# Routing weights of two mixture layers sent through DRAM, and weight loads issued in two later places

## The chip, the core and the metric

The kernel runs on one core of a Trainium2 chip. Five engines work side by side and meet only at semaphores: TensorE (PE) multiplies matrices into PSUM, VectorE (DVE) and ScalarE (ACT) read PSUM and SBUF, GpSimd (POOL) does small work, SyncE (SP) issues DMAs. The metric is the device time of one execution in microseconds, a median over runs.

## The reference

Eight residual layers act in turn on `x`, 32 sequences of 256 tokens with 128 features. Before each the tokens are normalised. The second and the fourth layer are the same mixture of eight experts, of which each token uses two; these are the layers that change:

```python
def _L0_ffn_ref(x, gate_w, w1, b1, w2, b2, w3, b3, sw1, sw2, sw3):
    xt = x.reshape(-1, D)                                  # 8192 x 128
    scores = softmax(xt @ gate_w.T)                        # 8 experts
    top_vals, idx = jax.lax.top_k(scores, 2)
    weights = take_along_axis(scores, idx, axis=1)
    xs = xt[:, None, :] * weights[:, :, None]
    for e in range(8):
        mask = idx == e
        h  = silu(xs @ w1[e].T + b1[e])
        x2 = h @ w2[e].T + b2[e]
        x3 = xs @ w3[e].T + b3[e]
        y += sum(x2 * x3 * mask[:, :, None], axis=1)
    z = silu(xt @ sw1.T) * (xt @ sw2.T) @ sw3.T            # shared expert, 2 x 128 wide
    return y + z
```

All experts are computed for all tokens; a token's input is scaled by its score for the expert (zero if the expert wasn't picked), and the mask takes out what the biases leave of the others.

## The kernel before

`build` holds `x` in SBUF for the whole program, as 64 tiles of 128 tokens, with mean and standard deviation per token. A stage named `load` reads `x` in four parts on SP's queue and the constants and all weights of all layers on ACT's queue (L2623 to L2626); ACT waits for all of them, and DVE takes the statistics of `x` meanwhile. Then each layer follows a small stage `finish_stats` (L170) that turns the statistics into mean and inverse deviation. Each stage ends with a barrier of all engines (L80): nothing of the next starts before every engine has issued all its instructions of this one, SP too.

A top-2 layer, `top2_ffn`, has three stages: `gate` normalises, transposes all tokens into `xT_all` and computes the logits; `softmax8` with `top2` ranks them on DVE and leaves the routing weights `g_all` (zero where not picked) and the mask `picked_all`, tokens on partitions; the third stage is a loop of 16 iterations over 512 tokens (two sequences). There features lie on partitions and tokens along the free dimension, so a token's weight has to stand in every partition. PE does that: for each expert four transposes of a broadcast column of `g` give `GB` (L815), four bf16 matmuls of `picked` give `MB` (L816), eight small matmuls per expert and iteration. DVE multiplies the tokens by `GB` into `xs` (L914); PE expands `xs` with `w3` into `X` (L828) and with `w1` into `H` (L837); ACT applies SILU with the bias (L899) and copies the mask to SBUF (L884); PE contracts with `w2` into the same `H` bank (L842); DVE forms `t1 = (X + b3) * mask` (`third`, L921) and `y = (H + b2) * t1` (`second`, L930), and adds it to `ysum` (L951). Steps 0 and 1 of the ten are the two halves of the shared expert, with `sw2` and `sw1`. At the end of an iteration PE adds the shared part (L865) and `ysum` (L870) into the bank `Y`, and DVE adds `Y` to `x` and takes new statistics (`residual`, L153 and L156).

The order on each engine is the order of the code; nothing reorders it. Semaphores count up: `now` waits for this iteration's count, `last` for the previous one's.

Of the kernel before, what the change touches and what calls it, by code (L numbers as in the profile page):

```python
# [13 lines left out]
F32 = mybir.dt.float32  # L14
# [155 lines left out]
def finish_stats(sh, name):  # L170

    nc = sh.nc
    with Stage(nc, name) as st:
# [3 lines left out]
        with nc.Block() as block:  # L177
            s, mean, rstd = sh.stats, sh.mean[:, 0:sh.tiles], sh.rstd[:, 0:sh.tiles]

# [542 lines left out]
def top2_ffn(sh, w, name):  # L722
# [5 lines left out]
    nc, NE, NS = sh.nc, 8, sh.seqs  # L728
    with ExitStack() as ctx:
# [3 lines left out]
        picked_all = keep("picked_all", [P, sh.tiles, NE])  # L733
        gate(sh, name + "_gate", w["B_gateT"], g_all, xT_all)

        def top2(st):

            half = sh.tiles // 2
            better, equal = st.sb("better", [P, half, NE, NE]), st.sb("equal", [P, half, NE, NE])
            rank = st.sb("rank", [P, half, NE])  # L740

            def run(vec, c):
                for b in range(2):
# [9 lines left out]
                    picked = picked_all[:, b * half:(b + 1) * half, :]  # L753
                    c.link(vec.tensor_scalar(picked, rank[:], 1.5, None, ALU.is_lt))
                    c.link(vec.tensor_tensor(g, g, picked, ALU.mult))
# [4 lines left out]
        N2 = 2 * T  # L760
        with Stage(nc, name) as st:
            g, picked = st.sb("g", [P, 4, NE]), st.sb("picked", [P, 4, NE], BF16)
            identb, touch = st.sb("identb", [P, P], BF16), st.sb("touch", [P, 1])
            xs, picked_f = st.sb("xs", [P, 4, N2]), st.sb("picked_f", [P, 2, N2])
            h, hz = st.sb("h", [P, 2, N2]), st.sb("hz", [P, 2, N2])
            t1, y, ysum = st.sb("t1", [P, 2, N2]), st.sb("y", [P, 2, N2]), st.sb("ysum", [P, N2])
            GB, MB, Y = (st.ps(n, 512) for n in ("g_ps", "picked_ps", "y_ps"))
            H = [st.ps("h0_ps", 512), st.ps("h1_ps", 512)]
            X = [st.ps("x0_ps", 512), st.ps("x1_ps", 512)]
            ch = st.chain()  # L770
            ready = st.semaphore("ready", 1)
            staged = st.semaphore("staged", 1)


            STEPS, SH = NE + 2, 2
            spread = st.semaphore("spread", NE, True)
            picked_sb, scaled = st.semaphore("picked_sb", NE, True), st.semaphore("scaled", NE, True)
            x_ps, h_ps = st.semaphore("x_ps", STEPS), st.semaphore("h_ps", STEPS)
            act_done = st.semaphore("act_done", STEPS, True)
            down, d_taken = st.semaphore("down", NE, True), st.semaphore("d_taken", NE, True)  # L780
            x_taken = st.semaphore("x_taken", STEPS, True)
            total = st.semaphore("total", 1)
            out_ps, out_read = st.semaphore("out_ps", 1, True), st.semaphore("out_read", 1, True)

            with nc.Block() as block:

                @block.gpsimd
                def _(pool):
                    pool.memset(touch[:], 0.0)
                    pool.tensor_copy(identb[:], sh.c("ident")).then_inc(ready.sem, 1)  # L790
                    st.give_credits(pool)
                    with pool.Fori(0, NS // 2) as i:
                        pool.wait_ge(spread.sem, spread.last(i))
                        pool.tensor_copy(g[:], g_all[:, bass.ds(4 * i, 4), :])
                        pool.tensor_copy(picked[:], picked_all[:, bass.ds(4 * i, 4), :]).then_inc(staged.sem, 1)

                @block.tensor
                def _(pe):
                    pe.wait_ge(ready.sem, 1)
                    with pe.Fori(0, NS // 2) as i:  # L800
                        xT = xT_all[:, bass.ds(i * N2, N2)]

                        def prev(sig, m, n):

                            if m > 0:
                                pe.wait_ge(sig.sem, sig.now(i, m))
                            else:
                                pe.wait_ge(sig.sem, sig.last(i, m + n))

                        def spread_expert(e):  # L810
                            prev(scaled, e, NE)
                            prev(picked_sb, e, NE)
                            for k in range(4):
                                c = slice(128 * k, 128 * k + 128)
                                pe.transpose(GB[:, c], g[:, k, e:e + 1].broadcast_to([P, P]), sh.c("ident"))  # L815
                                ins = pe.matmul(MB[:, c], picked[:, k, e:e + 1].broadcast_to([P, P]), identb[:],  # L816
                                                start=True, stop=True)
                            ins.then_inc(spread.sem, 1)

                        def source(n):  # L820
                            return xs[:, n % 4, :] if n >= SH else xT

                        def expand_x(n):
                            if n >= SH:
                                pe.wait_ge(scaled.sem, scaled.now(i, n - SH + 1))
                            prev(x_taken, n - 1, STEPS)
                            a = w["B_w3T"][:, 128 * (n - SH):128 * (n - SH) + 128] if n >= SH else w["B_sw2T"][:, 128 * n:128 * n + 128]
                            pe.matmul(X[n % 2][:], a, source(n), start=True, stop=True).then_inc(x_ps.sem, 1)  # L828

                        def expand_h(n):  # L830

                            if n in (2, 3):
                                pe.wait_ge(act_done.sem, act_done.now(i, n - 1))
                            else:
                                prev(d_taken, n - 3, STEPS)
                            a = w["B_w1T"][:, 128 * (n - SH):128 * (n - SH) + 128] if n >= SH else w["B_sw1T"][:, 128 * n:128 * n + 128]
                            pe.matmul(H[n % 2][:], a, source(n), start=True, stop=True).then_inc(h_ps.sem, 1)  # L837

                        def contract(n):
                            e = n - SH  # L840
                            pe.wait_ge(act_done.sem, act_done.now(i, n + 1))
                            pe.matmul(H[n % 2][:], w["B_w2T"][:, 128 * e:128 * e + 128], h[:, n % 2, :],  # L842
                                      start=True, stop=True).then_inc(down.sem, 1)

                        for n in range(SH):
                            expand_x(n)
                            expand_h(n)
                            if n == 0:
                                pe.wait_ge(staged.sem, staged.now(i))
                                spread_expert(0)  # L850
                        for n in range(STEPS):
                            if n >= SH:
                                contract(n)
                            if n + 2 < STEPS:
                                expand_x(n + 2)
                                if n + 1 < NE:
                                    spread_expert(n + 1)
# [1817 lines left out]
```

## Time and profile before

| | us |
|---|---|
| median of 3 runs (5891.5 to 5900.9) | 5891.85 |
| the profiled execution: its time | 5878.81 |
| its span | 5877.1 |
| PE busy in the span | 5129.0 (87%) |
| DVE busy | 3379.6 (58%) |
| ACT busy | 2019.4 (34%) |
| POOL busy | 542.5 (9%) |

The eight layers follow one another with barriers between them, so a share over the whole span says little of one layer. The first top-2 loop lies at 788 to 1355 us, the second at 1741 to 2306. A row of the timeline has the start, how long it ran, the engine, the line, what was written from what, and the number of pieces; a float32 product of 128x512 is shown as two pieces whose ends overlap the next start, so the distance between starts is what a piece costs PE.

### The profile page before, as it was taken

What the parts mean: (1) busy time and instruction counts of PE and PEld (TensorE: products, weight loads), DVE (VectorE), ACT (ScalarE), POOL (GpSimd) and SP (SyncE); (2) the same over time, 40 slices, a digit from 0 to 9 for tenths busy, and PEclk for the clock granted to TensorE, in tenths of its full rate; (3) what the DMA queues carried; (4) which work ended last, traced back from release to release, by engine and by line L of the source; (5) the groups of instructions that cost most, each with busy time, mean ns of one, the idle gap of its engine ahead of it and who ended that gap; (6) DMA issues with size and microseconds to landing.
All of it is one profiled execution on the core that took longest, in us unless ns stands there. A gap on an engine that the chain in (4) does not pass through costs nothing. (4 is left out here: it accounts for less than half of the span.)

```text
span 5877.1 us, 155368 instructions
## 1 busy us (share of the span) xinstructions
PE 5129.0 (87%) x62368; PEld 3462.7 (59%) x62368; DVE 3379.6 (58%) x6442; ACT 2019.4 (34%) x3732; POOL 542.5 (9%) x548
## 2 busy tenths in 40 slices
PE   5999879998969999999999997997877877766997
PEld 2555545455655555888888876775444444435776
DVE  4565566667866665555555544443566666654443
ACT  2444423335633333444444432222222222222222
POOL 2444300001210000000000000000111111110000
PEclk9999879999979999999999988998999899986999
DMA  3000000000000000000000000000000000000001
GB/s 103 0 0 0 0 0 0 0 0 1 0 0 0 0 0 0 0 0 0 0 0 0 0 0 0 0 0 17 19 19 18 15 21 19 19 15 0 0 0 29
DMA packets 38247, 43.53 MB, mean 7 GB/s; under 512 B 6736, under 2 KB 34608, under 8 KB 37552
## 3 DMA queue, kind: packets, MB, share of 16 engines
q1 hardware_dynamic: 32080, 27.90, 1.9%
q10 hardware_dynamic: 5856, 10.77, 0.6%
q8 instruction: 283, 4.64, 0.3%
q14 instruction: 28, 0.23, 0.0%
HBM read 14.96 MB, written 4.19 MB: 3 GB/s over the span
## 5 line engine op out<-in xcount | busy, mean ns | idle before, releaser
L1461 DVE SCALAR_TENSOR_TENSOR large_f<-large_qk_ps,large_e 128x512 f32<-128x512 f32 x257 | 177.8, 692 | 437.5 <-ACT large_e L1421 437.5
L1308 PE MATMUL large_o_ps<-large_v,large_A 128*128 128x65 f32 x3072 | 395.7, 279 | 4.1
L1308 PEld LDWEIGHTS large_o_ps<-large_v,large_A 128*128 128x128 f32 x3072 | 362.2, 192 | 38.2 <-issue 10.8
L496 ACT ACTIVATE latent_probs<-latent_ring 128x1024 f32<-128x1024 f32 x192 | 186.1, 1021 | 222.1 <-PE latent_ring L383 222.1
L1472 DVE TENSOR_TENSOR large_A<-large_scores,large_mask 128x768 f32<-128x768 f32 x256 | 242.9, 949 | 7.3 <-PE large_scores L1308 7.3
L581 DVE TENSOR_REDUCE latent_part<-latent_ring 128x8 f32<-128x1024 f32 x132 | 154.9, 1215 | 148.3 <-PE latent_ring L359 148.3
L1308 PE MATMUL large_scores<-large_f 64*128 64x256 f32 (+1 forms) x2048 | 238.3, 350 | 0.0
L1930 PE MATMUL delta_wide_bank<-delta_xT,delta_wtap 128*128 128x512 f32 x408 | 219.3, 672 | 15.8 <-DVE delta_outs L2320 13.0
L1308 PEld LDWEIGHTS large_scores<-large_f 64*128 64x128 f32 x2048 | 181.5, 186 | 85.9 <-issue 74.2
L1419 ACT ACTIVATE large_neg<-large_qk_ps 128x512 f32<-128x512 f32 x257 | 153.4, 597 | 217.5 <-PE large_qk_ps L1308 217.5
L1430 ACT COPY large_yT<-large_yT_ps 128x256 f32<-128x256 f32 x256 | 95.3, 372 | 357.0 <-PE large_yT_ps L1369 357.0
L1638 PE MATMUL ffn_f_h_ps<-ffn_f_xin,F_w 128*128 128x128 f32 x1024 | 150.7, 292 | 27.4 <-DVE ffn_f_selp L1721 26.6
L539 POOL TENSOR_SCALAR_AFFINE_SELECT latent_probs<-latent_probs 128x1024 f32<-128x1024 f32 x128 | 142.3, 1135 | 348.3 <-ACT latent_probs L496 346.1
L1638 PE MATMUL ffn_h_h_ps<-ffn_h_xin,F_w 128*128 128x128 f32 x1024 | 149.4, 291 | 27.4 <-DVE ffn_h_selp L1721 26.6
L1421 ACT ACTIVATE large_e<-large_neg 128x512 f32<-128x512 f32 x257 | 161.8, 630 | 8.1
L914 DVE TENSOR_TENSOR ffn_b_xs<-ffn_b_xT_all,ffn_b_g_ps 128x512 f32<-128x512 f32 x128 | 88.1, 688 | 131.1 <-PE ffn_b_picked_ps L816 131.1
L914 DVE TENSOR_TENSOR ffn_d_xs<-ffn_d_xT_all,ffn_d_g_ps 128x512 f32<-128x512 f32 x128 | 88.1, 688 | 128.9 <-PE ffn_d_picked_ps L816 128.9
L1915 POOL MEMSET delta_half<- 128x32 f32 x1 | 0.1, 124 | 1718.5 <-POOLq L80 1718.5
L1308 PE MATMUL large_qk_ps<-large_xT,large_wqp 128*128 128x256 f32 x514 | 156.6, 386 | 1.6 <-DVE large_f L1461 1.2
L405 PEld LDWEIGHTS latent_out_ps<-latent_probs,latent_v_pad 128*32 128x32 f32 x3072 | 95.8, 109 | 102.4 <-POOL latent_probs L539 76.1
L884 ACT COPY ffn_b_picked_f<-ffn_b_picked_ps 128x512 f32<-128x512 f32 x128 | 74.9, 585 | 235.5 <-DVE ffn_b_t L921 215.9
L884 ACT COPY ffn_d_picked_f<-ffn_d_picked_ps 128x512 f32<-128x512 f32 x128 | 74.9, 585 | 233.5 <-DVE ffn_d_t L921 215.9
(487 smaller groups left out, 12323.9 us busy)
## 6 DMA issues: line engine op xcount, KB each, us to landing
delta_prod<-delta_v_f SPq DMA_DIRECT2D x272, 70.0 KB
F_w<-F_w_dram ACTq DMA_DIRECT2D x2, 2048.0 KB, 20.0
out_dram<-x SPq DMA_DIRECT2D x1, 4096.0 KB, 15.9
consts<-const_dram ACTq DMA_DIRECT2D x1, 514.5 KB, 3.5
B_w1T<-B_w1T_dram ACTq DMA_DIRECT2D x1, 512.0 KB, 8.4
B_w3T<-B_w3T_dram ACTq DMA_DIRECT2D x1, 512.0 KB, 10.0
B_w2T<-B_w2T_dram ACTq DMA_DIRECT2D x1, 512.0 KB, 11.8
E_wqT<-E_wqT_dram ACTq DMA_DIRECT2D x1, 512.0 KB, 13.4
```

Of the source, the lines that this page charges most:

```text
L496: act.activation(probs[u][:, 8 * p:8 * p + 8, :], pair(T_SLOT[u][p]), ACT.Exp, scale=SCALE).then_inc(expd.sem, 1)
L539: pool.affine_select(at, at, [[0, 8], [1, P]], ALU.is_ge, 0.0, base=0, channel_multiplier=-1).then_inc(masked.sem, 1)
L581: ins = vec.tensor_reduce(out, pair(S_SLOT[u][p]).rearrange("p (j r) t -> p j r t", r=4), AX.X, ALU.max)
L884: act.copy(picked_f[:, e % 2, :], MB[:]).then_inc(picked_sb.sem, 1)
L914: vec.tensor_tensor(xs[:, (e + SH) % 4, :], xT, GB[:], ALU.mult).then_inc(scaled.sem, 1)
L1308: return pe.matmul(out, lhsT, rhs, start=start, stop=stop, **k)
L1419: act.activation(neg[:, p % 2, :], QK[:], ACT.Relu, scale=-1.0).then_inc(neg_ready.sem, 1)
L1421: act.activation(e[:, p % 2, :], neg[:, p % 2, :], ACT.Exp, scale=-1.0).then_inc(elu_in.sem, 1)
L1461: vec.scalar_tensor_tensor(f[:, p % 2, :], QK[:], 0.0, e[:, p % 2, :], ALU.max, ALU.add).then_inc(f_ready.sem, 1)
L1472: vec.tensor_tensor(A[:, p % 2].rearrange("p a (b t) -> p a b t", b=3), S[:, 1024 * (p % 2):1024 * (p % 2) + 1024].rearrange("p (a b t) -> ...
L1638: ins = pe.matmul(H[e % 2][:, P * m:P * m + P], w["F_w1"][:, w0:w0 + P], xin[:, :, e, :], start=True, stop=True)
L1930: return pe.matmul(out, lhsT, rhs, start=start, stop=stop, skip_group_check=True)
```

## The change

The routing weights no longer go through PE. After the ranking, DVE writes `signed = g + picked - 1`: the weight itself where the expert was picked, -1 where it was not. Four transposes per layer put it on (expert, tile) rows, ACT copies them to `gT`, and SP stores `gT` into a DRAM tensor `route` (256 KB). For each iteration SP loads 8 rows of 512 weights from it into all 128 partitions of one of two buffers `gB` (2.10 MB written per load). DVE scales with `max(gB, 0) * x` and masks with `(gB >= 0) * t1`. ACT now reads `X` and adds `b3` (`third`), DVE's mask is an operation of its own, `w2` products have banks of their own (`Z`), and the shared expert's four expansions of an iteration are issued at the end of the one before. Two iterations stand in the loop's body, the last two behind it. POOL leaves the loop.

Of the weights, only the six of layer 0 are loaded in `load`. 34 further transfers are issued by SP in the first `finish_stats` and waited for in the second; the three of the `F` layer are issued in the fifth and waited for in the sixth, into the space of the `A`, `B` and `C` weights.

On PE, one expert's step in the third stage of the first top-2 layer, before (rows L815 and L816 stand four times each in turn, of which two are shown):

```order
L842 MATMUL ffn_b_h_ps<-ffn_b_h,B_w2T 128x512 [waits ffn_b_act_done]
L825 REGISTER_ALU
L828 MATMUL ffn_b_x_ps<-ffn_b_xs,B_w3T 128x512 [waits ffn_b_x_taken,ffn_b_scaled]
L815 MATMUL ffn_b_g_ps<-consts,ffn_b_g 128x128 [waits ffn_b_picked_sb,ffn_b_scaled]
L816 MATMUL ffn_b_picked_ps<-ffn_b_identb,ffn_b_picked 128x128
L815 MATMUL ffn_b_g_ps<-consts,ffn_b_g 128x128
...
L837 MATMUL ffn_b_h_ps<-ffn_b_xs,B_w1T 128x512 [waits ffn_b_d_taken]
```

and now:

```order
L845 REGISTER_ALU
L847 MATMUL ffn_b_z_ps<-ffn_b_h,weights_in_turn 128x512 [waits ffn_b_d_taken,ffn_b_act_done]
L834 REGISTER_ALU
L840 MATMUL ffn_b_x_ps<-ffn_b_xs,weights_in_turn 128x512 [waits ffn_b_t1_done,ffn_b_scaled]
L842 MATMUL ffn_b_h_ps<-ffn_b_xs,weights_in_turn 128x512 [waits ffn_b_act_done]
```

The eight spreading matmuls between the `w3` and the `w1` product are gone, and three products follow one another; the `w3` product waits for ACT (`t1_done`) where it waited for DVE.

On DVE, one expert's step of the same loop before (`ffn_b_g_ps` is the spread weight, `ffn_b_t` is `t1`):

```order
L928 REGISTER_ALU [waits ffn_b_down]
L930 SCALAR_TENSOR_TENSOR ffn_b_y<-ffn_b_h_ps,B_b2T,ffn_b_t 128x512 [waits ffn_b_x_taken]
L913 REGISTER_ALU
L914 TENSOR_TENSOR ffn_b_xs<-ffn_b_xT_all,ffn_b_g_ps 128x512 [waits ffn_b_spread]
L919 REGISTER_ALU
L921 SCALAR_TENSOR_TENSOR ffn_b_t<-ffn_b_x_ps,B_b3T,ffn_b_picked_f 128x512 [waits ffn_b_picked_sb,ffn_b_x_ps]
L951 TENSOR_TENSOR ffn_b_ysum<-ffn_b_ysum,ffn_b_y 128x512 [waits ffn_b_vector_chain,ffn_b_d_taken]
```

and now (`ffn_b_gB` is the loaded weight):

```order
L940 REGISTER_ALU
L941 SCALAR_TENSOR_TENSOR ffn_b_t<-ffn_b_gB,ffn_b_t 128x512 [waits ffn_b_t1_done]
L947 SCALAR_TENSOR_TENSOR ffn_b_t<-ffn_b_z_ps,weights_in_turn,ffn_b_t 128x512 [waits ffn_b_masked,ffn_b_down]
L790 REGISTER_ALU
L932 SCALAR_TENSOR_TENSOR ffn_b_xs<-ffn_b_gB,ffn_b_xT_all 128x512 [waits ffn_b_h_ps]
L971 TENSOR_TENSOR ffn_b_ysum<-ffn_b_ysum,ffn_b_t 128x512 [waits ffn_b_vector_chain,ffn_b_d_taken]
```

Both have four operations per expert; the one that read `X` from PSUM and the mask now reads `gB` and `t1` from SBUF.

On SP, from the program's start, before (the delta layer follows at once):

```order
L2616 UNCONDITIONAL_BRANCH
L2619 DMA x<-x_dram 128x16x128 x4
L2615 UNCONDITIONAL_BRANCH
L1876 UNCONDITIONAL_BRANCH
L1887 DMA delta_prod<-delta_v_f 32x2x280 x48
L1849 UNCONDITIONAL_BRANCH
```

and now:

```order
L2666 DMA x<-x_dram 128x16x128 x4
L181 UNCONDITIONAL_BRANCH
L2643 DMA weights_in_turn<-B_gateT_dram 128x8
L2643 DMA weights_in_turn<-B_w1T_dram 128x1024
...
L2643 DMA G_wo<-G_wo_dram 128x128
L177 UNCONDITIONAL_BRANCH
L181 UNCONDITIONAL_BRANCH
```

Between the load of `x` and the next barrier SP issues 34 transfers; its wait for them stands after a later barrier.

The diff, cut to its core:

```diff
-def finish_stats(sh, name):
+def finish_stats(sh, name, on_sync=None):
...
+            if on_sync:
+                block.sync(on_sync)
...
+        signed = keep("signed", [P, NB, NE, TL])
+        route = nc.dram_tensor(f"{name}_route", [NB, NE, TL * P], F32, kind="Internal").ap()
...
+                    for n in range(NB // 2):
+                        t = slice(n * TL, n * TL + TL)
+                        ins = vec.scalar_tensor_tensor(signed[:, b * (NB // 2) + n].rearrange("p e t -> p t e"), picked[:, t, :], -1.0, g[:, t, :], ALU.add, ALU.add)
...
+                @block.sync
+                def _(sync):
+                    sync.wait_ge(gT_sb.sem, 1)
+                    sync.dma_start(route.rearrange("n e (t s) -> (e t) n s", s=P), gT[:]).then_inc(stored.sem, 16)
+                    sync.wait_ge(stored.sem, 16)
+                    for n in range(NI):
+                        if n >= 2:
+                            sync.wait_ge(masked.sem, masked.now(n - 2))
+                        t = 4 * n
+                        src = route[t // TL, :, t % TL * P:t % TL * P + N2]
+                        sync.dma_start(gB[n % 2][:], src.unsqueeze(0).broadcast_to([P, NE, N2])).then_inc(gB_in[n % 2].sem, 16)
...
-                                pe.transpose(GB[:, c], g[:, k, e:e + 1].broadcast_to([P, P]), sh.c("ident"))
-                                ins = pe.matmul(MB[:, c], picked[:, k, e:e + 1].broadcast_to([P, P]), identb[:],
...
+                    def one(i, s, last=False):                          # PE
+                        n = 2 * i + s
+                        expand(n, 2)
+                        expand(n, 3)
+                        for e in range(NE):
+                            if e == NE - 1:
+                                add_shared(n)
+                            contract(n, e)
+                            if e + 4 < STEPS:
+                                expand(n, e + 4)
+                        if not last:
+                            expand(n + 1, 0)
+                            expand(n + 1, 1)
+                        add_experts(n)
...
-                            act.copy(picked_f[:, e % 2, :], MB[:]).then_inc(picked_sb.sem, 1)
+                        act.activation(t1[:, e % 4, :], X[k % 2][:], ACT.Identity, bias=w["B_b3T"][:, e:e + 1]).then_inc(t1_done.sem, 1)
...
-                            vec.tensor_tensor(xs[:, (e + SH) % 4, :], xT, GB[:], ALU.mult).then_inc(scaled.sem, 1)
+                        vec.scalar_tensor_tensor(xs[:, e % 4, :], gB[s][:, e, :], 0.0, tokens(n), ALU.max, ALU.mult).then_inc(scaled.sem, 1)
...
+                        vec.scalar_tensor_tensor(t1[:, e % 4, :], gB[s][:, e, :], 0.0, t1[:, e % 4, :], ALU.is_ge, ALU.mult).then_inc(masked.sem, 1)
...
+                        for e in range(NE):                             # DVE
+                            if e + 1 < NE:
+                                mask(n, s, e + 1)
+                            second(n, e)
+                            if e + 4 < NE:
+                                scale(i, s, e + 4)
...
+        second = [k for k in weights_in if k[0] in "BCEG"]
+        def fetch_second(sync):
+            for k in second:
+                sync.dma_start(w[k], weights_in[k]).then_inc(second_sb, 16)
...
-            finish_stats(sh, f"norm{n}")
+            finish_stats(sh, f"norm{n}", {0: fetch_second, 1: wait_second, 4: fetch_late, 5: wait_late}.get(n))
```

## Rows read from the trace of the kernel before

**Rows 1.** windows, both top-2 loops: busy us by engine, PEclk, DMA, GB/s

```profile
793.00:1348.50 555.50, 535.35 (x2273) 277.50 (x2272) 373.74 (x615) 194.36 (x318) 5.44 (x30) 1.00 0.00 0
1746.00:2300.00 554.00, 534.22 (x2280) 277.94 (x2279) 374.31 (x616) 194.62 (x318) 5.45 (x30) 1.00 0.00 0
```

**Rows 2.** timeline, one expert on PE: start us, us, engine, line, tiles, pieces

```profile
942.32 1.02 PE L828 MATMUL ffn_b_x_ps<-ffn_b_xs,B_w3T 128*128 128x512 f32 x2
...
943.18 0.27 PE L815 MATMUL ffn_b_g_ps<-consts,ffn_b_g 128*128 128x128 f32 x1
...
943.85 1.08 PE L837 MATMUL ffn_b_h_ps<-ffn_b_xs,B_w1T 128*128 128x512 f32 x2
...
944.76 1.02 PE L842 MATMUL ffn_b_h_ps<-ffn_b_h,B_w2T 128*128 128x512 f32 x2
...
945.62 1.02 PE L828 MATMUL ffn_b_x_ps<-ffn_b_xs,B_w3T 128*128 128x512 f32 x2
```

**Rows 3.** timeline, the edge between two iterations on PE; brackets: idle before, releaser

```profile
962.77 1.95 PE L865 MATMUL ffn_b_y_ps<-B_sw3T,ffn_b_hz 128*128 128x128 f32 x16
965.46 1.16 PE L870 MATMUL ffn_b_y_ps<-consts,ffn_b_ysum 128*128 128x128 f32 x8 [0.74 <-DVE ffn_b_ysum L951]
```

**Rows 4.** final sums by tile, both layers: ns min/median/max, first to last start

```profile
L870 PE MATMUL ffn_b_y_ps<-consts,ffn_b_ysum x128: 274/275/378, 825.2 to 1352.0; 128*128 128x128 f32 x128
L870 PE MATMUL ffn_d_y_ps<-consts,ffn_d_ysum x128: 274/275/378, 1778.0 to 2303.0; 128*128 128x128 f32 x128
```

**Rows 5.** timeline of DVE: one residual pair, then four operations in a row

```profile
966.80 0.42 DVE L153 TENSOR_TENSOR x<-x,ffn_b_y_ps 128x256 f32 x1 [1.39 <-PE ffn_b_y_ps L870]
...
968.37 0.52 DVE L156 BATCH_NORM_STATS2 stats<-x  x2
...
992.30 0.69 DVE L914 TENSOR_TENSOR ffn_b_xs<-ffn_b_xT_all,ffn_b_g_ps 128x512 f32<-128x512 f32 x1 [0.69 <-PE ffn_b_picked_ps L816]
992.90 0.74 DVE L921 SCALAR_TENSOR_TENSOR ffn_b_t<-ffn_b_x_ps,B_b3T,ffn_b_picked_f 128x512 f32<-128x512 f32 x1
993.57 0.68 DVE L951 TENSOR_TENSOR ffn_b_ysum<-ffn_b_ysum,ffn_b_y 128x512 f32<-128x512 f32 x1
994.17 0.75 DVE L930 SCALAR_TENSOR_TENSOR ffn_b_y<-ffn_b_h_ps,B_b2T,ffn_b_t 128x512 f32<-128x512 f32 x1
```

**Rows 6.** groups by shape, DVE and ACT: count, busy us, mean ns, idle before

```profile
L2302 DVE SCALAR_TENSOR_TENSOR delta_nkq<-delta_kT,delta_betaB 128x512 f32<-128x512 f32 x17 | 11.8, 693 | 0.6
L899 ACT ACTIVATE ffn_b_h<-ffn_b_h_ps,B_b1T 128x512 f32<-128x512 f32 x128 | 88.5, 692 | 26.9 <-PE ffn_b_h_ps L837 26.9
```

**Rows 7.** timeline, start of the first top-2 loop's stage

```profile
787.88 0.10 POOL L789 MEMSET ffn_b_touch<- 128x1 f32 x1 [33.23 <-SPq L785]
...
793.77 0.69 DVE L914 TENSOR_TENSOR ffn_b_xs<-ffn_b_xT_all,ffn_b_g_ps 128x512 f32<-128x512 f32 x1 [6.83 <-PE ffn_b_picked_ps L816]
```

**Rows 8.** DMA, 0 to 60 us: packets, MB, share; KB, us to landing

```profile
q1 hardware_dynamic: 2112, 4.19, 23.2%
...
consts<-const_dram ACTq DMA_DIRECT2D x1, 514.5 KB, 3.5
```

**Rows 9.** windows, the slowest 2 us of the load phase

```profile
28.00:30.00 2.00, 0.00 (x0) 0.00 (x0) 0.00 (x0) 0.00 (x0) 0.00 (x0) 1.00 0.93 190
```

**Rows 10.** windows, PE's first work after the ranking stage

```profile
788.50:793.40 4.90, 4.84 (x12) 2.42 (x13) 0.00 (x0) 1.97 (x3) 0.36 (x2) 0.50 0.00 0
```

**Rows 11.** timeline, the load phase and the first normalisation

```profile
24.56 3.19 DVE L2636 BATCH_NORM_STATS2 stats<-x 128x6 f32<-128x128 f32 x16 [1.38 <-DMA x<-x_dram]
...
42.56 0.45 ACTq L2625 DMA_DIRECT2D G_wo<-G_wo_dram  x1
...
48.70 0.27 DVE L183 TENSOR_TENSOR mean<-stats 128x64 f32<-128x64 f32 x1 [20.95 <-PEq L80]
...
51.76 0.50 PEld L281 LDWEIGHTS latent_front_ps<-A_wuqT,A_wdq 32*128 32x128 f32 x2 [51.76 <-issue]
```

**Rows 12.** SP's issues of the delta layer, by tile: ns min/median/max

```profile
L1887 SPq DMA_DIRECT2D delta_prod<-delta_v_f x272: 585/597/2172, 4045.3 to 5224.9; - x136
```

More of the change, by code:

```diff
@@ L756, in top2 @@
+                    c.link(ins)
             return run
         softmax8(sh, name + "_top2", g_all, top2)
[L760 removed]
         with Stage(nc, name) as st:
[L762 to L769, printed above, removed]
[L770 to L785 removed]
@@ new lines, in top2_ffn, with ago, iterations @@
+            out_ps, out_read = st.semaphore("out_ps", 1), st.semaphore("out_read", 1, True)
+            def ago(eng, sig, n, m):
+                eng.wait_ge(sig.sem, sig.now(n, m) if m > 0 else sig.last(n, m + sig.per))
+            def iterations(eng, one):
+                if NI > 2:
+                    with eng.Fori(0, NI // 2 - 1) as i:
+                        for s in range(2):
+                            one(i, s)
+                one(NI // 2 - 1, 0)
+                one(NI // 2 - 1, 1, True)
@@ L903, in _ @@
+                    act.wait_ge(ready.sem, 1)
+                    act.activation(touch[:], touch[:], ACT.Silu)
+                    act.wait_ge(gT_ps.sem, 1)
+                    act.copy(gT[:].rearrange("r n t -> r (n t)"), Y[0:rows, 0:NB * P]).then_inc(gT_sb.sem, 1)
+                    for k in range(SH):
+                        shared_gate(0, k)
+                    iterations(act, one)
                 @block.vector
@@ L941, in _, with front, one @@
+                    def front(i, s):
+                        for e in range(2):
+                            scale(i, s, e)
+                        for k in range(SH):
+                            shared(2 * i + s, k)
+                    def one(i, s, last=False):
+                        n = 2 * i + s
+                        c.restart()
+                        for e in range(2, 4):
+                            scale(i, s, e)
+                        mask(n, s, 0)
                         for e in range(NE):
-                            second(e)
@@ L955, in _ @@
                                     ins.then_inc(total.sem, 1)
-                        vec.wait_ge(out_ps.sem, out_ps.now(i))
-                        for s in range(2):
-                            residual(sh, vec, c, 2 * i + s, Y[:, T * s:T * s + T].rearrange("p (a b) -> p a b", a=2), out_read if s else None)
+                        if not last:
+                            front(i + s, 1 - s)
+                        vec.wait_ge(out_ps.sem, out_ps.now(n))
+                        for q in range(2):
+                            residual(sh, vec, c, 2 * n + q, Y[:, T * q:T * q + T].rearrange("p (a b) -> p a b", a=2), out_read if q else None)
+                    front(0, 0)
+                    iterations(vec, one)
 def top2_ffn_first(sh, w):
```

258 lines of the change are left out of this document (122 added, 136 removed).

## Prediction

> **What bounds the kernel now.** I read the stretch table first. In the first top-2 loop PE is busy 535.35 of 555.50 us at the full granted clock, DVE 373.74 and ACT 194.36; the second layer repeats it [rows 1]. So the timeline of one expert comes next, on PE, to see whether PE is full or only waits with work in hand. Its starts are 942.32 (the `w3` product), 943.18 (the first spreading matmul), 943.85 (`w1`), 944.76 (`w2`), 945.62 (the next `w3`) [rows 2]: 0.86, 0.67, 0.91 and 0.86 us, each starting as the last one's columns end, 3.30 us with no hole. A 128x512 product therefore costs 0.86 us of PE, and spreading one expert's weights and mask costs 0.67 plus 0.05 of the following 0.91. PE sets the pace there, and eight such spreads go.
>
> Then the edge of an iteration: 16 pieces of the shared down-product from 962.77, a wait of 0.74 us for DVE's last sum, 8 pieces from 965.46 that span 1.16 [rows 3]. This final sum starts at 825.2 in the first of the 16 iterations and its last piece at 1352.0, in the other layer at 1778.0 and 2303.0 [rows 4]. The last piece starts about 0.85 after its group, so an iteration takes (1352.0 - 0.85 - 825.2) / 15 = 35.06 us and 34.94 us; I use 35.0.
>
> **The loop, new.** PE keeps 28 products of 128x512 per iteration (10 `w3`/`sw2`, 10 `w1`/`sw1`, 8 `w2`): 28 x 0.86 = 24.1 us. The shared down-product is 16 pieces, (1.95 - 0.28) / 15 = 0.11 apart, 1.8 us; the final sum 8 x (1.16 - 0.28) / 7 = 1.0 us [rows 3]. That is 26.9 us of PE. The 64 spreading matmuls (8 x 0.72 = 5.8 us) are gone; the other 2.3 us of the 35.0 are waits at the edge. I let them go too, for this reason: PE now runs the next iteration's four shared products (3.4 us) between the last `w2` product and the final sum. What is late there is `w2` done (1.02 after its start), DVE's `second` 0.75 and add 0.69, about 2.7 us with the handovers, 1.8 after the product's columns are through, so 3.4 us cover it.
>
> Does DVE keep up? Four DVE operations in a row start at 992.30, 992.90, 993.57, 994.17: 0.60 for a multiply, 0.66 for an operation with a scalar, 0.60 for an add; one pair of residuals takes 966.80 to 968.89 [rows 5]. An operation of the new kind (`scale`, `mask`: two SBUF operands, a constant) has a nearest row of 693 ns [rows 6], against 0.74 to 0.75 us with a scalar column [rows 5], so 0.60 to 0.66 between starts. Per iteration: 16 x 0.63 + 8 x 0.66 + 7 x 0.60 + 4 late adds that wait 0.12 for `second` + 2 x 0.60 + 2.1 = 23.4 us under 26.9. In the tight part (the experts that still scale ahead) it is 0.63 + 0.66 + 0.63 + 0.60 = 2.5 us against PE's 3 x 0.86 = 2.58. ACT has 18 operations of at most 0.69 [rows 6], 12.4 us. What an operation waits for also lies far enough back: `w2` of expert e is three products (2.6 us) after its `w1`, while the SILU takes 0.69. So I take 26.9, with 26.3 below (if the products run nearer 0.84) and the second rival's 29 above.
>
> Per layer that is 15 x (35.0 - 26.9) = 121.5 us. The last iteration has no following shared products (-3.4) and shows the wait of 1.8 instead: 1.6 more.
>
> **The start of each layer, new and on the path.** The stage begins at 787.88, and DVE's first scaling comes at 793.77 [rows 7]. New in front of it: four transposes, ACT's copy, the store of 256 KB, the wait for it, and the first 2.10 MB load. The copy, I estimate, ends 2.8 us after the stage begins: four transposes and ACT's table load run side by side, then some 0.6 us for the copy. For the store the nearest row is `consts`, 514.5 KB landed in 3.5 us [rows 8]; I take 3.5, bounds 2 and 6. For the load: queue 1 moved 2112 packets of 1984 bytes in 23.2% of 16 engines x 60 us, 105 ns each [rows 8], so 64 packets of 2 KB per engine take 6.7 us; at the slowest stretch of the load phase, 190 GB/s [rows 9], 11.0. I take 9 with start and completion. The first scaling then starts at about 787.9 + 2.8 + 3.5 + 9 = 803.2, 9.4 us later. From there to the first final sum it was 31.4 us (825.2 - 793.8); now two scalings and a multiply (1.9), 24 products (20.6), 1.8, four shared products (3.4): 27.7, and 1.2 for the clock, 28.9. Net 6.9 later. Four more DVE operations per layer in the ranking stage, about 0.3 each: 1.2. Together 8.1 us lost per layer, bounds 4 and 20.
>
> The clock term: after the long idle of the ranking stage PE's first 4.90 us were granted 0.50, the lower level of 1.2 GHz [rows 10]. PE now works some 7 us and idles some 7 again before the loads land. If it restarts low, 4.9 us at half speed lose 2.4; if not, nothing; I take the middle. The Trainium skill (TensorE: Matmul & The Clock Gate, Part 1) says the throttled state is the default, to which an idle engine returns, and activity releases it; by that rule the whole 2.4 falls due and the sum is 2.4 us worse over both layers.
>
> A layer gains 121.5 + 1.6 - 8.1 = 115, both 230 us.
>
> **The later loads (n = 2 and on)** I cost at nothing. Each may start when the eighth mask of iteration n-2 is done, about 3 us before that iteration's sums end, and is needed one iteration later: some 28 us for a transfer of 7 to 11. If that cover went, the iteration would be as long as the transfer. SP has nothing else queued in this loop.
>
> **The weights at the program's start.** Now `x` is through DVE's statistics at 24.56 + 3.19 = 27.75, and DVE then idles 20.95 us until 48.70 because ACT waits for all weights; the last is issued at 42.56, and the first layer starts at 51.76 [rows 11]. The new kernel waits for `x`, the constants and the six `A` weights: 4.19 MB of `x` are 2112 x 105 ns / 16 = 13.9 us [rows 8], 0.67 MB more about 2.2, so `x` lands near 18, its statistics end near 21.2, and the normalisation starts near 22. But the gain is not 26 us: the other 34 transfers are issued by SP inside the normalisation's block, and every engine meets a barrier behind it. An issue takes 0.45 us on ACT [rows 11] and 0.597 in the median on SP [rows 12], so 15.3 to 20.3 us, which covers the arithmetic (3.1 us from 48.70 to 51.76, barrier and all). The first layer starts near 22 + 17.8 + 0.7 (an estimate for the barrier) = 40.5; that is 11 less than 51.76, and I book 10. Bounds: 13.7 with the short issue; if issues back up as they did before (44 in 42.56 us, 0.97 each), 34 take 33 us and 3 us are lost. The late `F` weights are three issues (1.8 us) beside the same arithmetic in norm4, and land during the long layer after it: nothing.
>
> **Sum.** 230 + 10 = 240 us from the profiled execution, 5878.81 us (span 5877.1 and 1.7 around it): 5639. That execution lies 13.0 below the median of the runs, 5891.85, and I carry the difference over: 5652 us.
>
> **Rivals.**
> *DVE and the handovers set the pace.* If the two-operand operations start 0.69 apart and `second` 0.75, the sum for DVE is 16 x 0.69 + 8 x 0.75 + 7 x 0.68 + 1.4 + 2.1 = 25.3; with 0.1 us for each of 37 semaphore waits it is 29.0, 2.1 over PE. That costs 2.1 x 32 = 67: 5719 us. For it: three engines now pass each expert through six handovers, and DVE goes from 67% of the stretch to nearly nine tenths. Against it: the row of four operations shows starts 0.60 to 0.67 apart although each had its own waits [rows 5]. Chance 0.20.
>
> *The broadcast load is slow, and the kernel is slower than before.* All 128 partitions read the same eight runs of 2 KB, and no row of this trace shows many readers of one place. The place is SP's load for iteration n, the waiter DVE's first `scale`. It decides below 2.10 MB / 26.9 us = 78 GB/s, and below 60 GB/s (35.0 us) the layer is slower than now. At 50 GB/s it is 42 us: 32 x 7 = 224, less 10: about 6106 us. Against it: the slowest stretch seen still moved 190 GB/s, three times what is needed [rows 9]. Chance 0.05. The Trainium skill (SBUF — State Buffer, "A bandwidth-pool intuition that's wrong") gives the HBM crossbar 32 ports of about 22.5 GB/s; were all these reads to fall on one port, an estimate from that page is 93 us per load and some 1860 us more. No run here shows it.
>
> *The weights still hold the start.* The issues back up and nothing or less is won there: 5652 + 10 to 13 = 5665, inside the first case's own range.
>
> **From cases to numbers.** The forecast 0.74, own range 5610 to 5690 (26.3 to 27.9 us an iteration, 4 to 20 us at a layer's start, -3 to 13.7 at the program's). DVE's pace 0.20, the slow broadcast 0.05, nothing gained 0.01. The range for 8 in 10 is 5600 to 5715, which takes in most of DVE's case. A difference of 0.2%, 12 us, is about what a measurement of this kernel tells from none: faster 0.94, same 0.01, slower 0.05.
>
> **What would show it.** Right: final sums of a layer 26.9 us apart, PE busy over 95% of the loop, the first scaling near 15 us after the stage begins, each 2.10 MB load landing in 7 to 12 us, the first layer starting near 40 us. DVE's rival shows as PE waiting for `xs` or `hz` with DVE busy over 90%; the broadcast's as DVE waiting for a DMA at each iteration's first `scale`. I am wrong as a whole if iterations stay above 30 us.

## The result, and the profile after

| | before | after |
|---|---|---|
| runs of one call, median (range), us | 5894.46 (5891.5 to 5900.9, 4 runs) | 5572.59 (5570.62 to 5577.95, 4 runs) |
| ratio, 95% interval | | 0.9454 (0.9438 to 0.947) |
| profiled execution, us | 5878.81 | 5570.62 |

The forecast was 5652 us with a range of 5600 to 5715. The direction was right; the time fell 27 us below the range. Profile against profile the gain is 308.2 us where 240 were booked. Where it lies is read by taking the first start of each stage's first tile in both traces and subtracting; each stage's length, in us:

| stage | before | after | gain | booked |
|---|---|---|---|---|
| up to the first layer | 52.2 | 43.6 | 8.6 | 10 |
| first top-2 layer | 646.6 | 533.7 | 112.9 | 115 |
| second top-2 layer | 644.2 | 532.8 | 111.4 | 115 |
| delta-rule layer, code unchanged | 1281.9 | 1208.1 | 73.8 | 0 |
| the other five layers together | 3252.1 | 3250.7 | 1.4 | 0 |

The places that the prediction worked out gave 232.9 of 240 us. Another 73.8 us came from a layer that the diff does not touch.

First the top-2 loops, which answer to [rows 1, 4]: the windows of the first loop (columns: us, busy us of PE, PEld, DVE, ACT, POOL, clock, DMA, GB/s), then the final sums by tile in both layers (ns min/median/max, first to last start).

```profile
850.00:1230.00 380.00, 378.43 (x1146) 189.38 (x1145) 328.16 (x552) 171.56 (x254) 0.00 (x0) 1.00 0.35 72
```

```profile
L861 PE MATMUL ffn_b_y_ps<-consts,ffn_b_ysum x128: 272/275/377, 830.4 to 1230.3; 128*128 128x128 f32 x128
```

```profile
L861 PE MATMUL ffn_d_y_ps<-consts,ffn_d_ysum x128: 272/275/377, 1670.7 to 2070.6; 128*128 128x128 f32 x128
```

PE is busy 99.6% of the loop, DVE 86%, and an iteration takes (1230.3 - 0.85 - 830.4) / 15 = 26.60 us in either layer: PE sets the pace, as forecast with 26.9.

The start of the loop's stage, to be held against [rows 7]: the timeline of the first layer (start us, us, engine, line, tiles; in brackets the idle time before and what ended it), and the transfers with KB and the median us to landing.

```profile
780.57 0.10 POOL L820 MEMSET ffn_b_touch<- 128x1 f32 x1 [34.48 <-POOLq L80]
...
782.56 0.39 SPq L809 DMA_DIRECT2D ffn_b_route<-ffn_b_gT  x1
...
784.92 1.00 SPq L816 DMA_DIRECT2D ffn_b_gB<-ffn_b_route  x2
...
800.49 1.29 DVE L932 SCALAR_TENSOR_TENSOR ffn_b_xs<-ffn_b_gB,ffn_b_xT_all 128x512 f32<-128x512 f32 x2 [20.86 <-DMA ffn_b_gB<-ffn_b_route]
```

```profile
ffn_b_gB<-ffn_b_route SPq DMA_DIRECT2D x16, 2048.0 KB, 15.6
...
ffn_b_route<-ffn_b_gT SPq DMA_DIRECT2D x1, 256.0 KB, 2.3
```

The store took 2.3 us where 3.5 were booked, the broadcast load 15.6 where 9 were (2.10 MB in 15.6 us is 134 GB/s). The first scaling comes 19.9 us after the stage begins, not 15.3.

The program's start, beside [rows 11]:

```profile
23.78 0.36 SPq L2643 DMA_DIRECT2D weights_in_turn<-B_gateT_dram  x1
...
41.51 0.84 SPq L2643 DMA_DIRECT2D G_wo<-G_wo_dram  x1
```

```profile
23.83 0.27 DVE L186 TENSOR_TENSOR mean<-stats 128x64 f32<-128x64 f32 x1 [0.91 <-PEq L80]
...
25.61 0.55 DVE L195 RECIPROCAL rstd<-norm_var 128x64 f32<-128x64 f32 x1 [0.29 <-ACT norm_var L201]
43.24 0.36 DVE L619 TENSOR_REDUCE latent_lane<-consts 128x1 f32<-128x4 f32 x4 [17.08 <-PEq L80]
```

The 34 issues take SP from 23.78 to 42.35, 0.55 us each; the arithmetic is through at 26.2, and DVE idles 17.08 us until the barrier behind the issues opens.

Now the layer that nobody touched. The windows of its loop, before and after, from the second to the last half (a half is two sequences; columns as above):

```profile
4073.00:5182.00 1109.00, 875.24 (x30053) 487.68 (x30054) 667.81 (x998) 280.31 (x531) 136.29 (x43) 0.91 0.08 19
```

```profile
3839.00:4882.00 1043.00, 851.89 (x30093) 476.83 (x30094) 664.87 (x997) 279.82 (x531) 136.59 (x43) 0.93 0.09 20
```

The work is equal, instruction for instruction up to records missing from a trace; PE alone is busy 23 us less and idle 43 us less. What its weight loads wait for in these stretches (us in total, times, longest), before and after:

```profile
PEld delta_chain_bank L1930 <- issue: 419.0, 484, 3.0
```

```profile
PEld delta_chain_bank L1953 <- issue: 362.9, 471, 2.8
```

"issue" means that nothing the profile knows of was waited for. The DMA view of the stretch of before (packets, MB, share of 16 engines) shows a queue that carries instructions, not data:

```profile
q1 hardware_dynamic: 19200, 17.22, 6.5%
q8 instruction: 245, 4.01, 1.4%
```

This loop fetches its instructions anew all the time: 245 packets of 16384 bytes, 16 per half, one every 4.5 us. All other stages together have 20 such packets on that queue. One stall (a stretch in which PE stands still) at close range in the kernel before: PE's weight loads in the second group of 128 small products of a half (columns: start us, us, engine, line, tiles, loads; in brackets the idle time before), and then the DMA view from 4436 to 4442 (slices of 0.15 us).

```profile
4437.49 1.09 PEld L1930 LDWEIGHTS delta_chain_bank<-delta_V,delta_N 32*32 32x32 f32 x117 [0.97 <-issue]
4441.23 0.20 PEld L1930 LDWEIGHTS delta_chain_bank<-delta_V,delta_N 32*32 32x32 f32 x11 [2.65 <-issue]
```

```profile
GB/s 0 0 0 0 0 0 0 0 0 0 0 0 0 0 0 0 0 109 0 0 0 0 0 0 0 0 0 0 0 0 0 0 0 0 0 0 0 0 0 0
...
q8 instruction: 1, 0.02, 1.3%
```

In the middle of a group, with all operands there, PE stops at 4438.58 after 117 of 128 loads; a fetch begins at 4438.6, and PE goes on at 4441.23. Over the loop, such stalls inside the groups of small products (over 0.3 us) add up to 133 us before and 82 after, and each ends 2.2 to 3.0 us after the last fetch began. Most of them sit at a few fixed places of a half. Counted in PE's weight loads from the transposition that opens a half, these are 110, 236, 363, 510, 637, 764, 891 before and 59, 566, 693, 820 after. Neighbours lie 126 to 127 weight loads apart, which is one piece of 16384 bytes, or whole multiples of it; in one of the two halves of the loop's body all places lie some 20 further, hence the step from 363 to 510. With whole pieces taken off, before and after differ by 51 places.

### The profile page after: what moved, and what is told of

It is laid out like the page before. It is cut to its first block and busy times, and to the rows that moved or that the text cites. A ratio compares the mean times of both kernels' runs of the same rounds, so it can differ in the third digit from the quotient of the medians.

```text
span 5568.9 us, 150206 instructions
## 1 busy us (share of the span) xinstructions
PE 4883.0 (88%) x60328; PEld 3315.6 (60%) x60328; DVE 3366.0 (60%) x6450; ACT 2020.4 (36%) x3674; POOL 530.4 (10%) x482
## 5 line engine op out<-in xcount | busy, mean ns | idle before, releaser
L1661 PE MATMUL ffn_f_h_ps<-ffn_f_xin,weights_in_turn 128*128 128x128 f32 x1024 | 150.7, 292 | 27.4 <-DVE ffn_f_selp L1744 26.6
L1661 PE MATMUL ffn_h_h_ps<-ffn_h_xin,weights_in_turn 128*128 128x128 f32 x1024 | 149.3, 290 | 27.4 <-DVE ffn_h_selp L1744 26.6
L1661 PEld LDWEIGHTS ffn_f_h_ps<-ffn_f_xin,weights_in_turn 128*128 128x128 f32 x1024 | 129.7, 198 | 40.8 <-issue 31.1
L1760 DVE COPY ffn_h_selT<-ffn_h_selT_ps 128x256 f32<-128x256 f32 x128 | 54.3, 425 | 164.7 <-PE ffn_h_selT_ps L1667 158.4
L1331 PE MATMUL large_qk_ps<-large_xT,large_wkp 128*128 128x256 f32 x514 | 153.3, 380 | 0.0
L1661 PEld LDWEIGHTS ffn_h_h_ps<-ffn_h_xin,weights_in_turn 128*128 128x128 f32 x1024 | 128.5, 197 | 41.5 <-issue 31.8
## 6 DMA issues: line engine op xcount, KB each, us to landing
ffn_b_gB<-ffn_b_route SPq DMA_DIRECT2D x16, 2048.0 KB, 15.6
```

Of the source, the lines that this page charges most:

```text
L1331: return pe.matmul(out, lhsT, rhs, start=start, stop=stop, **k)
L1661: ins = pe.matmul(H[e % 2][:, P * m:P * m + P], w["F_w1"][:, w0:w0 + P], xin[:, :, e, :], start=True, stop=True)
```

## The experiments

**Is it the place of PE's code?** Theory A: the change put another number of instructions ahead of this loop, so that the ends of the 16384-byte pieces fall elsewhere in its body. Rivals: B, the new addresses in SBUF; C, TensorE's clock; D, something else of the new top-2 code. The edit adds N small products to PE ahead of the delta layer's first:

```
+                for _ in range(N):
+                    mm(X[0][own(0), 0:HS], ident[own(0), 0:HS], ident[own(0), 0:HS])
                 for n in range(3):
                     for tau in range(TAPS):
                         ins = pe.transpose(Y[n][:, col(tau)], w["G_conv"][:, TAPS * n + tau:TAPS * n + tau + 1].broadcast_to([P, P]), ident)
```

N = 64, on the kernel before:

> The kernel before, with 64 extra 32x32 products on PE (128 instructions, a weight load and a product each) ahead of the delta layer's first product, written to a bank that nothing reads then. The result stays the reference's. They cost some 2 to 4 us themselves. Theory A (place of PE's code): PE's loop body in the delta layer is fetched anew on every pass in pieces of 16384 bytes, one about every 4 us, and what the change did there was to move that body by the number of instructions ahead of it (390 more by my count of the built programs, about one piece and a half of 256 instructions of 64 bytes). 128 instructions are half a piece, so this kernel has nearly the phase of the kernel after: the delta loop gets 50 to 75 us shorter, the rest stays, near 5825 us. Theory B (addresses in SBUF, since the change lays out the weights anew): nothing but the cost of the products, 5881 to 5900 us. Theory C (TensorE's granted clock, by what ran before the layer): as B.

N = 128, on the kernel before:

> The same with 128 extra products (256 instructions, one whole piece). The result stays the reference's. Theory A: the phase is that of the kernel before again, so the delta loop keeps its length within 15 us, and the program is 0 to 10 us longer than before (5885 to 5905). If any shift of the code, or any product ahead of the loop, changed the loop, it would move here as in the run with half as many. Theories B and C: only the cost of the products, as in that run.

N = 64, on the kernel after:

> The kernel after, with the same 64 products at the same place. The result stays the reference's. Theory A: the body now lies nearly as in the kernel before, and the delta loop gives its 50 to 75 us back: near 5640 us. Theories B and C: 5571 to 5580 us.

And the other part of the change alone, the new loading with the old top-2 layers (the diff of the function `build` and of `finish_stats` is that of the change):

> The kernel before with the second part of the change alone: weights in the new layout (A, B, C and later F in one tensor by turns), the constants and A loaded first, 34 transfers issued in norm0, the F weights in norm4; the top-2 layers as before. The result stays the reference's. PE's instructions are those of before, one for one, so theory A expects the delta loop as before, and the program 8.5 us faster through its start alone: 5870 (from the profiled 5879) to 5886 us. Theory B (addresses in SBUF) expects the delta loop 50 to 75 us shorter as well: near 5800 us.

Measured: 5916.48, 5900.13, 5577.11 and 5881.86 us, one run each, with before at 5885.84. Theory A's numbers for the first and third missed (near 5825 and near 5640), and the first lies above what B and C gave for it as well. The trace showed why A missed: each of these products is four instructions on PE, two weight loads and two products, so 64 of them are 256 instructions, and the stalls still sat at 110 and 59. These runs moved the loop by whole pieces; they are controls, and A was still untested. They tell something else: a shift of the code by whole pieces, or products ahead of the loop, does not bring the gain or take it. The fourth run speaks against B: with the new layout the delta stage took 1293.8 us, 11.9 more than before and not 50 to 75 less, while the first layer started at 42.3 us. It leaves C and D open.

The four that decide, N = 26 on before, then 39, 13 and 26 on after:

> The kernel before with 26 extra products ahead of the delta layer. The trace of the run with 64 of them counts four instructions for each (two weight loads, two products), 256 in all: a whole piece of PE's code, and the next run two; so neither had moved the loop against the pieces, and theory A has not been tested yet. It now has more behind it: in the profile of before, PE's stalls inside the groups of small products of the delta loop always sit at the same places of the body, a piece apart (places 110, 236, 363, 510, 637, 764, 891 of a half), and after each PE goes on 2.2 to 2.9 us after a fetch of 16384 bytes has begun; in the kernel after they sit 51 places earlier (59, 566, 693, 820). The result stays the reference's. 26 products are 52 places: the stalls should sit at 58 and so on, as in the kernel after, and the delta stage should be 60 to 80 us shorter than the 1282 to 1294 us of before: program near 5815 us. Rival D (what ran before the layer, or something else of the new top-2 code: another engine's code, its DMAs): 1280 to 1320 us as in all kernels with the old top-2 code, program near 5890 us.

> The kernel after with 39 extra products (78 places: 59 - 78 is 108 modulo a piece, where the stalls of before sit). The result stays the reference's. Theory A: the delta stage takes 1275 to 1300 us in place of 1208, program 5640 to 5665 us. Rival D: 1208 to 1220 us, program near 5575 us.

> The kernel after with 13 extra products (stalls at 33 modulo a piece). The result stays the reference's. Theory A: another delta stage again, somewhere from 1190 to 1300 us, with the stalls 26 places earlier than in the kernel after; it doesn't say which. Rival D: 1208 to 1216 us.

> The kernel after with 26 extra products (stalls at 7 modulo a piece). The result stays the reference's. Theory A: as in the run with 13, from 1190 to 1300 us, the stalls 52 places earlier than in the kernel after. Rival D: 1208 to 1220 us.

Measured: 5818.93, 5652.12, 5655.95 and 5733.61 us, before at 5883.59. The first two are at A's numbers (5815; 5640 to 5665) and far from D's (5890; 5575). For the other two A gave only a wide band for the delta stage, 1190 to 1300 us: with 13 products it took 1290.2, inside, with 26 it took 1365.9, above the band and further still from D's 1208 to 1220. The same view as above (start us, us, engine, line, tiles, loads), in the after kernel with 39 products, and its DMA view from 4286 to 4292:

```profile
4287.28 0.93 PEld L1953 LDWEIGHTS delta_chain_bank<-delta_V,delta_N 32*32 32x32 f32 x97 [1.41 <-issue]
4290.69 0.51 PEld L1953 LDWEIGHTS delta_chain_bank<-delta_V,delta_N 32*32 32x32 f32 x31 [2.48 <-issue]
```

```profile
GB/s 0 0 0 0 0 0 0 0 0 0 0 0 0 0 0 109 0 0 0 0 0 0 0 0 0 0 0 0 0 0 0 0 0 0 0 0 0 0 0 0
```

The group that ran whole in the kernel after is cut, as in the kernel before; PE stops at 4288.21, the fetch begins at 4288.25. In the before kernel with 26 products the same group runs whole, as it does in the kernel after; the first row is that of the kernel with 26 products, the second that of the kernel after:

```profile
4427.36 1.18 PEld L1930 LDWEIGHTS delta_chain_bank<-delta_V,delta_N 32*32 32x32 f32 x128 [0.76 <-issue]
```

```profile
4324.31 1.20 PEld L1953 LDWEIGHTS delta_chain_bank<-delta_V,delta_N 32*32 32x32 f32 x128 [0.97 <-issue]
```

The length of the loop is read from one row per kernel, ACT's 17 activations of the tile `delta_v_f`, one per half; here before, before with 26, after, after with 39, after with 26, and the new loading alone:

```profile
L2153 ACT ACTIVATE delta_v_f<-delta_wide_bank x17: 597/597/598, 4044.6 to 5182.6; 128x512 f32<-128x512 f32 x17
```

```profile
L2155 ACT ACTIVATE delta_v_f<-delta_wide_bank x17: 597/597/599, 4048.5 to 5129.2; 128x512 f32<-128x512 f32 x17
```

```profile
L2176 ACT ACTIVATE delta_v_f<-delta_wide_bank x17: 597/597/597, 3809.2 to 4882.2; 128x512 f32<-128x512 f32 x17
```

```profile
L2178 ACT ACTIVATE delta_v_f<-delta_wide_bank x17: 597/597/598, 3814.1 to 4956.3; 128x512 f32<-128x512 f32 x17
```

```profile
L2178 ACT ACTIVATE delta_v_f<-delta_wide_bank x17: 597/597/597, 3816.5 to 5037.0; 128x512 f32<-128x512 f32 x17
```

```profile
L2156 ACT ACTIVATE delta_v_f<-delta_wide_bank x17: 597/597/597, 4035.6 to 5186.9; 128x512 f32<-128x512 f32 x17
```

Over all kernels, one traced execution each, by the first place at which the stalls sit (with whole pieces of about 127 weight loads taken off):

| place | loop, us (last minus first activation) | kernels |
|---|---|---|
| 7 | 1220.5 | after + 26 |
| 33 | 1152.6 | after + 13 |
| 58 | 1080.7 | before + 26 |
| 59 | 1073.0, 1073.9, 1072.6, 1080.7, 1074.3 | after; after + 64; the three below that leave PE's code alone |
| 85 | 1093.6 | the best one below + 51 |
| 109 | 1142.2 | after + 39 |
| 110 | 1137.9, 1164.9, 1145.0, 1151.3 | before; + 64; + 128; new loading alone |

The place decides, whichever top-2 code ran: A is shown, B and D are out. At place 110 the loop varies by 27 us among four kernels, which is less than half of the step from there to place 59. C is no cause of its own: a few products more or less ahead of the loop move its time either way, and the clock follows the place as well. PE was at the lower level, 1.2 GHz, for 272 us of the delta stage before and 239 in the before kernel with 26 products; for 218 after, 278 in the after kernel with 39 products and 366 with 26. How much of a slow loop is the stall itself and how much the lower clock was not separated; in the two windows above, 43 of the 66 us are idle time, and 23 are the same instructions taking longer. The count of 390 instructions that the first expectation gives for the change would move the stalls by 67 places (390 less a piece of 256, two to a place), and 51 were found, so which instructions of the change make up the shift stays open.

**Do the later loads cost anything?** The kernel after with the first two loads of each layer alone:

```
-                    for n in range(NI):
-                        if n >= 2:
-                            sync.wait_ge(masked.sem, masked.now(n - 2))
+                    for n in range(2):
...
-                            vec.wait_ge(gB_in[s].sem, gB_in[s].now(i))
+                            vec.wait_ge(gB_in[s].sem, 16)
```

> The kernel after without the 14 later loads of routing weights in each top-2 layer: all iterations use the weights of the first two, so the routed outputs of the others are not the reference's. If the later loads (15.6 us each, two in flight with 27 us of work over each) cost nothing, as the prediction had it, an iteration stays 26.6 to 26.7 us and each layer 533 us; program 5565 to 5580 us. Rival: the loads take part in the pace (SBUF writes beside DVE and PE, PE's waits for scaled tokens), then the iterations get shorter, by up to 0.5 us each, 15 us over both layers.

Measured: 5583.34 us, one run, a little over the bound. The layers took 533.8 and 532.3 us, the iterations 26.60 as in the kernel after (the final sums of the first layer below), and the excess lies in the delta stage (1215.3) and the two expert-choice layers, the sixth and the eighth (5.7 more together). The later loads cost nothing, as forecast.

```profile
L859 PE MATMUL ffn_b_y_ps<-consts,ffn_b_ysum x128: 272/275/377, 831.3 to 1231.2; 128*128 128x128 f32 x128
```

**What the two remaining waits are worth.** SP's issues beside the first layer in place of norm0:

```
-def latent_attention(sh, w):
+def latent_attention(sh, w, on_sync=None):
...
+            if on_sync:
+                block.sync(on_sync)
...
-            finish_stats(sh, f"norm{n}", {0: fetch_second, 1: wait_second, 4: fetch_late, 5: wait_late}.get(n))
-            layer(sh, w)
+            finish_stats(sh, f"norm{n}", {1: wait_second, 4: fetch_late, 5: wait_late}.get(n))
+            layer(sh, w, fetch_second) if n == 0 else layer(sh, w)
```

> The kernel after, with the 34 weight transfers issued by SP beside the first layer instead of beside norm0 (that layer gives SP nothing to do). The result stays the reference's. PE's code is unchanged, so the delta layer should stay at 1208 us. If the first layer waits for the issues alone (23.8 to 42.4 us in the kernel after), it now starts near 27 us in place of 43.2: 16 us gained, near 5556 us. Rival: the first layer's start was held by the landing of the A weights or by the barrier, and nothing moves (5565 to 5578 us); or the 34 transfers, now issued beside the first layer, hold that layer up, and it gets longer than 660.5 us.

Measured: 5559.48 us, one run. The first layer starts at 27.4 instead of 43.6 and takes 660.4 us as ever: the issues alone held it, 16.2 us. Its first tile:

```profile
L164 DVE TENSOR_SCALAR latent_xhat<-x,mean,rstd x68: 335/530/1210, 27.4 to 660.6; 128x128 f32 x60, 128x128 f32<-128x128 f32 x8
```

The same with each broadcast load in four pieces:

```
-                        sync.dma_start(gB[n % 2][:], src.unsqueeze(0).broadcast_to([P, NE, N2])).then_inc(gB_in[n % 2].sem, 16)
+                        for p in range(4):
+                            of = slice(2 * p, 2 * p + 2)
+                            src = route[t // TL, of, t % TL * P:t % TL * P + N2]
+                            sync.dma_start(gB[n % 2][:, of, :], src.unsqueeze(0).broadcast_to([P, 2, N2])).then_inc(gB_in[n % 2][p].sem, 16)
```

> The kernel after with two edits that leave PE's code alone: the 34 weight transfers beside the first layer, as in the run before, and each load of routing weights cut into four transfers of two experts with a semaphore each, so that the first scaling waits for a quarter. The result stays the reference's. Expected: 16 us from the start; at each top-2 layer's start the first scaling, 15.6 us after the load's issue in the kernel after, about 6 us after it, so 8 to 10 us per layer: 5538 us in all (5530 to 5550). Rival: the pieces share the same rate so that the first lands as late as the last (nothing gained there, near 5556), or the three additional waits per iteration on DVE lengthen the loop (32 x 0.3 us, 10 us).

Measured: 5546.43 us median (5538.6 to 5547.34, 4 runs), 0.939 of before (0.9363 to 0.9417), the best of all. The two layers took 523.9 and 523.1 us, 9.8 and 9.7 less than in the kernel after. The first scaling in its timeline:

```profile
768.52 8.57 SPq L820 DMA_DIRECT2D ffn_b_gB<-ffn_b_route  x7
774.16 1.29 DVE L936 SCALAR_TENSOR_TENSOR ffn_b_xs<-ffn_b_gB,ffn_b_xT_all 128x512 f32<-128x512 f32 x2 [10.93 <-DMA ffn_b_gB<-ffn_b_route]
```

It follows the first issue by 5.6 us instead of 15.6, and iterations stay at 26.60.

Last, the same with 51 products ahead of the delta layer:

> The same with 51 extra products ahead of the delta layer, so that the stalls of PE's code fetches should sit at 84 modulo a piece (59 - 102 + 127.5), a place between that of the kernel after (59, delta stage 1208 us) and that of the one before (110, 1282 us). The result stays the reference's. Theory A says only that the delta stage differs and the stalls sit there; by the neighbours 1200 to 1290 us, of which 5 are the products themselves.

Measured: 5566.64 us median (5565.65 to 5574.5, 4 runs), 0.9428 of before (0.94 to 0.9456). The stalls sit at 85, the delta stage takes 1237.8 us: slower by 27, of which the products themselves are some 5, so the place that the change hit by chance is the best of those tried.

## Why the prediction was wrong in size

The step that failed is the **sum**: "230 + 10 = 240 us from the profiled execution, 5878.81 us ...: 5639". It takes every layer that the diff leaves alone at its old time. For the five other untouched layers that held within 2.3 us each; for the delta layer it was 73.8 us off, because the change moved that layer's loop against the pieces in which PE's code is fetched. No rival named it, and no bound of the range held it. The measured median lies 79 us under the forecast: these 73.8, some 11 by the last step of the list below, 1.4 in the other layers, less the 7.1 that the places worked out fell short. That the miss was a gain is luck; the sign was open: at place 7 the same change loses 84 us in that layer (1365.9 against 1281.9, some 3 of them the added products). The sum of the places that were worked out is 232.9 us, which would have given 5646 from the profiled execution and lies inside the range.

The steps one by one:

- *PE sets the pace, 26.9 us an iteration:* right, 26.60, so the first layer's loop gained 126.9 us where 121.5 + 1.6 were booked; the products run at the granted full clock with 99.6% busy. The rival of DVE's pace is out: PE's weight loads wait 6.6 us for scaled tokens in the whole layer.
- *Start of each layer, 8.1 us lost:* mis-sized. First sum minus stage begin was 37.3 us [rows 4, 7] and is 49.8 (830.4 - 780.6): 12.5 lost, against 6.9. The load is the term: 15.6 us for 9, less 1.2 that the store gave back. It lies inside the bounds of 4 to 20. This miss of some 5 us and the loop's of 4 cancel in large part, so 112.9 and 111.4 us lie nearer to the forecast of 115 than its terms do. The bound of the load itself, 11.0, was wrong: it took 190 GB/s from the loading of `x`, where each partition gets its own data [rows 9].
- *The clock at the restart, the middle of nothing and 2.4 us:* PE restarts low, after 15 us without a product (787.4 to 802.4); the windows show the lower level, 1.2 GHz, for the first 5.5 us from the first scaling on, in which PE is busy 3.57. At half speed that loses about 1.8 us, more than the 1.2 booked. By the rule of the Trainium skill cited in the prediction (TensorE: Matmul & The Clock Gate, Part 1) PE would restart low; the trace agrees, with these 5.5 us at 0.50.

```profile
800.50:806.00 5.50, 3.57 (x4) 1.51 (x5) 4.33 (x7) 0.69 (x1) 0.00 (x0) 0.50 0.57 184
```

- *Later loads at nothing:* right, shown by leaving them out.
- *The slow broadcast:* it is slower than thought, 134 GB/s, but far from the 78 at which it would decide; and 15.6 us a load is far from the 93 of the estimate that the prediction sets beside this rival.
- *The program's start, 10 us:* right, 8.6; its cause, the issues before the barrier, is shown by moving them. By its own terms the worst bound was 3.9 us lost (55.7 against 51.76), not 3.
- *The step from the profiled execution to the median, +13:* before spreads over 5878.81 to 5925.99 us in all its runs, after over 5570.62 to 5577.95. The 13 us are part of before's spread and did not carry over.

## What to carry to other kernels

Before a sum takes the unchanged stages at their old time, look in the DMA view for a stage that keeps fetching instructions, with "issue" as the main wait of its engine: its time can depend on how many instructions of that engine stand ahead of it, in either direction. Try two or three paddings there (the count of added instructions missed by 16 places here); a gain or loss in a stage that the diff does not touch is settled by moving the code alone, in both kernels. A transfer that many waiters need only in parts is best cut into these parts, and issues that a barrier waits for belong beside a long stage.

## What was not expected of the hardware

- The time of a loop with about 2000 weight loads and as many products on PE per half (30054 in 15 halves) varied from 1073 to 1220 us with the place of its code; fetches are of 16384 bytes, and at the stalls PE went on 2.2 to 3.0 us after one had begun.
- A small fp32 product is four instructions on PE: 64 of them left 128 weight loads and 128 products in the trace.
- A load that gives all 128 partitions the same 16 KB ran at 134 GB/s; a quarter of it was there 5.6 us after its issue.
